# Tail of a first attention layer: a decode unit, two bias rows and the PSUM banks around them put elsewhere

**Trace summary.** How to read it: one execution, slowest core, us unless ns; L and a number is a source line. 1 busy time by engine, 2 the same in 40 slices (tenths; PEclk the granted TensorE clock), 3 DMA queues, 4 the chain that set the end, 5 groups by cost and what they waited for, 6 DMA issues and landing times. The chain is left out here.

```text
span 957.6 us, 16709 instructions
## 1 busy us (share of the span) xinstructions
PE 882.5 (92%) x5373; PEld 516.0 (54%) x5373; DVE 759.9 (79%) x1813; ACT 599.5 (63%) x1410; POOL 668.1 (70%) x831
## 2 busy tenths in 40 slices
PE   6998999999999999999999998779995998879998
PEld 4654556655555655565555565425563554434555
DVE  6868998898899888988888997876888758873232
ACT  5788878868777877788677786355442455424321
POOL 2668898999899998999898897673563522355231
PEclk9999999999999999999999999889997899999999
DMA  9555555543344344444444445400781003400001
GB/s 339 174 114 141 127 115 134 116 78 72 72 84 78 69 76 82 78 70 76 78 71 74 83 77 150 138 1 1 156 147 34 1 1 88 88 23 1 23 22 44
DMA packets 223402, 81.33 MB, mean 85 GB/s; under 512 B 215717, under 2 KB 215897, under 8 KB 222425
## 3 DMA queue, kind: packets, MB, share of 16 engines
q1 hardware_dynamic: 223320, 80.33, 38.2%
HBM read 25.74 MB, written 2.12 MB: 29 GB/s over the span
## 5 line engine op out<-in xcount | busy, mean ns | idle before, releaser
L979 POOL TENSOR_TENSOR parts<-prob,parts 128x512 f16<-128x512 f32 (+3 forms) x256 | 247.1, 984 | 13.2 <-ACT parts L1165 3.1
L973 POOL TENSOR_SCALAR prob<-prob,sinv 128x512 f32<-128x512 f32 (+3 forms) x256 | 154.6, 604 | 64.6 <-DVE sinv L1505 44.3
L1174 ACT ACTIVATE prob<-prob,smin 128x512 f32<-128x512 f32 (+3 forms) x256 | 140.5, 550 | 49.4 <-DVE smin L1486 49.2
L1165 ACT ACTIVATE parts<-prob 128x512 f16<-128x512 f32 (+3 forms) x256 | 119.9, 468 | 59.3 <-POOL prob L973 49.7
L1486 DVE CUSTOM_DVE_ANT_0 prob<-bank,alibi 128x512 f32<-128x512 f32 (+3 forms) x256 | 110.9, 485 | 16.2 <-PE bank L99 10.7
L1888 PE MATMUL bank<-turned,v_hi 128*128 128x128 f16 (+3 forms) x512 | 102.6, 300 | 8.6 <-DMA turned<-parts 8.2
L99 PE MATMUL bank<-hT_hi,wqk_hi 128*128 128x512 f16 x256 | 97.8, 382 | 0.4 <-DVE hT_lo L538 0.3
L99 PE MATMUL bank<-hT_lo,wqk_hi 128*128 128x512 f16 x256 | 97.8, 382 | 0.0
L99 PE MATMUL bank<-hT_hi,wqk_lo 128*128 128x512 f16 x256 | 97.7, 382 | 0.0
L1442 DVE TENSOR_SCALAR onehot<-idx,entry,lutb 128x1072 f16<-128x1072 f16 x116 | 85.4, 777 | 0.0
L1401 DVE SCALAR_TENSOR_TENSOR q_lo<-bank,bcol,q_hi 128x512 f16<-128x512 f32 x64 | 47.9, 748 | 42.5 <-ACT q_hi L1127 42.2
(11 more groups left out here) (304 smaller groups left out, 2378.8 us busy)
## 6 DMA issues: line engine op xcount, KB each, us to landing
turned<-parts SPq DMA_TRANSPOSE x272, 2.9
stage<-in_wqk SPq DMA_DIRECT2D x8, 512.0 KB, 4.2
idx<-in_idx SPq DMA_DIRECT2D x1, 2144.0 KB, 14.4
stage<-in_wv SPq DMA_DIRECT2D x4, 512.0 KB, 5.9
stage<-in_wo SPq DMA_DIRECT2D x4, 512.0 KB, 4.0
gate<-gate_rows SPq DMA_DIRECT2D x4, 512.0 KB, 4.3
entpw<-in_entpw SPq DMA_DIRECT2D x2, 1024.0 KB, 5.5
entwT<-in_entwT SPq DMA_DIRECT2D x2, 1024.0 KB, 7.6
```

Source lines behind the costliest of these rows:

```text
L973: g.tensor_scalar(part, part, sinv[:, t:t + 1], PS, ALU.mult, ALU.mult).then_inc(s_norm, 1)
L979: g.tensor_tensor(prob_part(1, t), prob[:, SOFF[t]:SOFF[t] + (t + 1) * P], prob_part(0, t), ALU.subtract).then_inc(s_plo0, 1)
L1165: act.activation(prob_part(0, t), prob[:, SOFF[t]:SOFF[t] + (t + 1) * P], ACT.Copy).then_inc(s_phi0, 1)
L1174: act.activation(part, part, ACT.Exp, bias=smin[:, t:t + 1], scale=-1.0, accum_out=ssum[:, t:t + 1]).then_inc(s_exp, 1)
```

**Old kernel.**

| what | value |
|---|---|
| time, median of 3 runs | 958.02 us (956.91 to 958.79) |
| the profiled execution: its time, its span | 959.38 us, 957.6 us |
| busy TensorE, VectorE, ScalarE, GpSimd | 92%, 79%, 63%, 70% of the span |
| granted TensorE clock, whole span | 0.973 |
| granted clock 560-600, 600-620, 620-640, 640-660, 660-680 us | 1.00, 0.83, 0.94, 0.81, 1.00 |
| TensorE busy in the same five stretches | 36.21 of 40, then 13.41, 15.33, 17.72 and 17.52 of 20 us |

**Computes.**

```python
# layer 0, feed-forward
amp = sigmoid(x @ amp_w + amp_b)
ph = tanh(x @ ph_w + ph_b) * pi
h = (cos(ph) + sin(ph)) * amp
for l in range(2):
    e = h @ ent_w[l] + ent_b[l]
    h = layer_norm(h + e @ ent_pw[l] + ent_pb[l], ln3_g[l], ln3_b[l])
    t = einsum('bsd,pdf->pbsf', h, path_w[l]) + path_b[l][:, None, None, :]
    mod = cos(phase[l]) + sin(phase[l])
    h = layer_norm(h + sum(t * mod[:, None, None, :], axis=0), ln4_g[l], ln4_b[l])
# layer 1, feed-forward
w = lut[idx]                       # 16 table values: "decode"
out = einsum('bsh,oh->bso', x, w)
```

**Modification.**

- VectorE's second decode unit of step `NSTEP`, chunk 1, is done ahead of the second attention's first projection instead, by the existing `decode_late`.
- The function of ScalarE that made two bias rows is cut in two: the copies with their sums stay where they were, and the subtraction and rounding come between the third batch's sigmoids and tanhs.
- VectorE makes the first two row means ahead of a weight's low half and a wrap instead of behind them.
- The fourth batch's sigmoid products use banks 6 and 7 and its tanh products banks 2 and 3, the other way round than before; so the first two wait for the second batch's reads, and the last two for all of the third's.
- The bias rows of the second pair of stages use bank 7 instead of bank 5, and the waits of `u` 1, 2 and 3 follow from that.

```diff
--- before.py
+++ after.py
@@ -747,7 +747,10 @@
         return bank[4 + i // 2]
 
     def z_bank(b, j):
-        return bank[(0, 1, 2, 3)[j] if b < LASTB else (2, 3, 6, 7)[j]]
+        return bank[(0, 1, 2, 3)[j] if b < LASTB else (6, 7, 2, 3)[j]]
+
+    def row_out(i):
+        return bank[4 if i < 2 else 7][0:1, i % 2 * D:(i % 2 + 1) * D]
 
     b3 = layout(w3.pos[0])
     P3 = BIG
@@ -1228,13 +1231,15 @@
                     gain = WS if i == 0 else gcols[:, gain_col(i) + c:gain_col(i) + c + 1]
                     act.activation(wst_hi[:, i, c, :], wst[i][:, c, :], ACT.Copy, scale=gain).then_inc(s_whi2, 1)
 
-            def bias_row(*two):
+            def bias_copy(*two):
                 act.wait_ge(s_rmm, two[-1] + 1)
                 for i in two:
-                    ps = w_bank(i)[0:1, i % 2 * D:(i % 2 + 1) * D]
                     if i > 1:
                         act.wait_ge(s_rlo, i - 1)
-                    act.activation(wrows[i % 2][:], ps, ACT.Copy, accum_out=rsum[:, i:i + 1]).then_inc(s_rf, 1)
+                    act.activation(wrows[i % 2][:], row_out(i), ACT.Copy, accum_out=rsum[:, i:i + 1]
+                                   ).then_inc(s_rf, 1)
+
+            def bias_hi(*two):
                 for i in two:
                     act.wait_ge(s_rmean, i + 1)
                     act.activation(wrows[i % 2][:], wrows[i % 2][:], ACT.Identity, bias=rmean[:, i:i + 1]
@@ -1265,8 +1270,10 @@
             for c in range(KT):
                 act.wait_ge(s_ltq, c + 1)
                 act.activation(hT_hi[:, c, last_tokens], tq1[:, c, :], ACT.Copy).then_inc(s_lhi, 1)
-            bias_row(0, 1)
-            z_act(2)
+            bias_copy(0, 1)
+            z_act(2, (0,))
+            bias_hi(0, 1)
+            z_act(2, (1,))
             z_act(3)
             act.preload_act_table(ACT.Sin)
             sine(0)
@@ -1291,7 +1298,8 @@
                     act.activation(xn_hi[u % 2][:, t, :], stage_bank(b, t), ACT.Copy, scale=rstd[:, i:i + 1]
                                    ).then_inc(s_xh, 1)
                 if u == 0:
-                    bias_row(2, 3)
+                    bias_copy(2, 3)
+                    bias_hi(2, 3)
                 if WFIRST <= u < WFIRST + WPIECES:
                     j = u - WFIRST
                     act.wait_ge(s_wscaled, j + 1)
@@ -1542,7 +1550,6 @@
                     decode_add(n, m, 1, r)
                 if n == NSTEP:
                     decode_last(0)
-                    decode_last(1)
                 if n == NSTEP + 1:
                     weight_centre(1)
                     weight_centre(3)
@@ -1628,10 +1635,10 @@
             v.wait_ge(s_lhi, 2)
             v.tensor_tensor(hT_lo[:, 1, last_tokens], tq1[:, 1, :], hT_hi[:, 1, last_tokens], ALU.subtract
                             ).then_inc(s_llo, 1)
+            row_mean(0)
+            row_mean(1)
             weight_lo(0)
             wrap(1)
-            row_mean(0)
-            row_mean(1)
             row_lo(0)
             row_lo(1)
             wrap(2)
@@ -1725,6 +1732,7 @@
                     v.tensor_tensor(v1_lo[:, ds(b * TB + 2 * i, 2), :], bank[4 + i][:, :].rearrange(
                         "p (t d) -> p t d", t=2), v1_hi[:, ds(b * TB + 2 * i, 2), :], ALU.subtract
                         ).then_inc(s_plo, 1)
+            decode_late(v, 1)
             projections(0)
             v.wait_ge(s_xb2, B)
             ln2.normalise(v, 1)
@@ -1899,7 +1907,7 @@
                         if 0 < b < LASTB:
                             pe.wait_ge(s_act2, 4 * (b - 1) + 2 * w + f + 1)
                         elif b == LASTB:
-                            pe.wait_ge(s_act2, 4 * LASTB if w == 0 else 4 * (LASTB - 1))
+                            pe.wait_ge(s_act2, 4 * LASTB if w == 1 else 4 * (LASTB - 1))
                         split3(pe, z_bank(b, 2 * w + f)[:, :],
                                [((amph_hi[:, w, c, f * P:(f + 1) * P], amph_lo[:, w, c, f * P:(f + 1) * P]),
                                  (hT_hi[:, c, b * S:(b + 1) * S], hT_lo[:, c, b * S:(b + 1) * S]))
@@ -1908,7 +1916,7 @@
             def stage_row(i):
 
                 l = i // 2
-                out = w_bank(i)[0:1, i % 2 * D:(i % 2 + 1) * D]
+                out = row_out(i)
                 pe.wait_ge(s_wc, weight_done(i))
                 pe.wait_ge(s_browm, 2)
                 terms = []
@@ -1944,6 +1952,7 @@
             for u in range(NU):
                 st, b = stage_of(u)
                 if u == 1:
+                    pe.wait_ge(s_act2, 4 * B)
                     stage_row(2)
                     stage_row(3)
                 if st == 0:
@@ -1953,9 +1962,9 @@
                         pe.wait_ge(s_wlo2, weight_done(0))
                         pe.wait_ge(s_brow[st], 16)
                         pe.wait_ge(s_act2, 4 * LASTB)
-                    if b == 1:
-                        pe.wait_ge(s_act2, 4 * B)
                     if b == 2:
+                        pe.wait_ge(s_rf, 2)
+                    if b == 3:
                         pe.wait_ge(s_rf, 4)
                 else:
                     pe.wait_ge(s_fT[b], 32 * st)
```

**Predicted.** TensorE, busy 92% of the span, gains only in idle and slow-clock stretches: 4.5, 2.6, 7.0 and 2.8 sum to 16.9 us. VectorE's queue, 15.5 us earlier, then sets the pace; at most 0.5 us is paid: 943.0 us, range 939.0 to 949.0.

**After the run.** The edit saved 1.2% of the run time.

The changed kernel takes 947.67 us, the median of 20 runs, beside 959.07 us for the kernel before, also of 20; the ratio is 0.988, with a 95% interval of 0.9857 to 0.9903. That is 11.4 us less, by the interval between 9.3 and 13.7 us. Three of the 20 runs of the changed kernel took 967.5 to 990.1 us at mean granted clocks of 0.958 to 0.927 and are left out of the ratio; the other 17 lie between 943 and 957 us, and their clocks go along with that, from 0.984 down to 0.970. So a single trace tells where time went, but not the last few microseconds of the total. The profiled runs are 959.38 us (clock 0.973) before and 946.26 us (0.982) after, 13.1 us apart.

The account below looks back on a forecast made before the run.

Parts of the forecast that it names:

- the two waits: Tail of the first attention: TensorE idles 4.99 us before the last output product and 6.96 us before the fourth batch's products.
- First wait: Last context's low half, behind VectorE's second decode unit: about 4.5 us come free, plus 2.6 us of slow clock behind it.
- Second wait: Fourth batch's products, behind a late row mean: new order and swapped banks free 7.0 us, plus 2.8 us of slow clock.
- What is kept: VectorE's queue of wraps and sine products moves up by less than TensorE's 16.9 us, an estimated 15.5, then sets the pace.
- The danger that both waits are only handed on to VectorE's queue: Tail: VectorE's queue takes over both waits; with a costly unit at the projections 960.5 us; same 0.03, slower 0.03.
- The unit at the projections: Decode unit returns in a 3.25 us hole before the first projection's low half, costs about as much; at most 0.5 us paid.
- The danger that the prediction named: First projection: the unit takes 5.7 us beside a busy GpSimd, 2.5 us beyond its hole; part of the 960.5 us case.

**Why the prediction was right, and which terms were off.**

The prediction was a faster kernel at 943.0 us, between 939 and 949; it took 947.67 us beside 959.07 us. The direction and the two waits were right. The time lies in the upper half of the range, and the gain was too large in the forecast: 15 us, outside the measured interval of 9.3 to 13.7 us with its middle at 11.4. By the traces it was 14.1 us at the start of the second attention. All times in traces are counted from the output product before the last one of the first attention.

**The main cause** is that TensorE no longer waits twice in the tail of the first attention, and does not lose its full clock after those waits. With the decode unit alone moved, the kernel took 955.41 us beside 960.05 us. With all but that unit changed it took 950.39 us beside 960.05 us. Up to the second attention the traces of these two kernels win 5.4 and 7.7 us, 13.1 together, and the changed kernel wins 14.1. So neither part hides the other, and by the traces they add up to within 1 us. By the medians they come to 4.6 and 9.7 us, more than the 11.4 us of both together, but within the intervals.

**First wait.** The step said that the second decode unit holds the last context's low half for 4.5 us and that the half clock behind it costs 2.6 us, 7.1 in all. Measured: the wait fell from 4.99 to 0.48 us, with the unit alone moved as in the changed kernel, where the first sigmoid came 6.7 us earlier. In the traced run of the changed kernel a transpose by DMA took 0.5 us of it, with 2.06 us of waiting where there were 0.94 and 0.66 before.

**Second wait.** The step said that a row mean queued behind a weight and a wrap costs 7.0 us, and the half clock behind it 2.8 us. Measured: 9.8 us, 16.5 less 6.7. The cause is the mean and not the banks: with only the two row means put earlier, in the kernel before, TensorE's wait fell from 6.96 to 0.87 us, the fourth batch's products took 5.2 us instead of 7.9, and the kernel took 953.8 us beside 960.05 us. The prediction gave order and banks together the credit; the banks and the divided bias rows are worth the last 0.9 us of the wait.

**Clock.** The granted clock in the two stretches was 0.83 and 0.81 before, behind waits of 4.99 and 6.96 us. Without those waits TensorE was granted 1.00 from 600 to 640 us. About 5.2 us of the 16.5 were therefore busy time at the lower of TensorE's two levels, 1.2 GHz in place of 2.4: 2.5 us from the last output product to the first sigmoid (5.3 us, then 2.8), and 2.7 us in the fourth batch's products (7.9 us, then 5.2). Who counts idle time alone misses them. From 640 to 660 us the changed kernel was granted 0.91, behind its new wait of 2.11 us.

**What is kept.** This is the step that failed, in its size. It said that VectorE's queue of wraps and sine products moves up by 15.5 us and then sets the pace. It set the pace, and its first sine product did come 15.4 us earlier (53.5 us after the output product before, 38.1 us after the change). But from there to the weight piece that releases the second pair's bias rows it took 9.2 us in place of 7.4, and the bias rows came 13.6 us earlier. In the kernel before, GpSimd was idle beside the first two sine products. Moved up, they meet the second four of GpSimd's eight products for the second gate. Here are the sine products of three batches in the kernel before, in two groups:

```profile
653.44 1.29 DVE L1610 SCALAR_TENSOR_TENSOR sigm<-tanh,sigm 128x512 f32<-128x512 f32 x2 [0.42 <-ACT tanh L1248]
656.68 3.45 DVE L1610 SCALAR_TENSOR_TENSOR sigm<-tanh,sigm 128x512 f32<-128x512 f32 x4
```

And here are those of the kernel after, with GpSimd's products beside them:

```profile
638.54 2.34 DVE L1617 SCALAR_TENSOR_TENSOR sigm<-tanh,sigm 128x512 f32<-128x512 f32 x2
642.63 4.40 DVE L1617 SCALAR_TENSOR_TENSOR sigm<-tanh,sigm 128x512 f32<-128x512 f32 x4
631.23 6.31 POOL L1064 TENSOR_TENSOR gg<-gate,rows 128x256 f32<-128x256 f32 x4
637.62 4.54 POOL L1068 TENSOR_TENSOR gate<-gate,rows 128x256 f32<-128x256 f32 x4
642.24 1.48 POOL L1073 TENSOR_TENSOR hT_lo<-sigm,hT_hi 128x512 f16<-128x512 f32 x1
```

The six VectorE products take 2.0 us more, and the low half for which TensorE waits 2.11 us starts only when GpSimd's queue is through. With the four later products of GpSimd left out of the changed kernel, the first two sine products took 1.28 us, TensorE began that stage without a wait, and the bias rows came 15.9 us earlier than in the kernel before, close to the forecast 15.5. That settles where 2.3 us went at the bias rows. It does not make them a gain to be had: in that run TensorE met another wait of 1.66 us, was granted a lower clock there (0.83 in place of 0.91 between 640 and 660 us), and reached the second attention 0.9 us later than in the changed kernel. The danger that both waits are only handed on to VectorE's queue came true for 2.9 of TensorE's 16.5 us. The GPSIMD Engine Reference of the Trainium skill, section 8 (Key points), says that GpSimd shares its SBUF interfaces with VectorE, with contention for instructions with two SBUF inputs. By that rule the sine products, which read two tiles in SBUF, can be held up beside GpSimd's; the traces agree, with 2.34 us beside the four gate products against 1.28 us without them.

**The unit at the projections.** The step said that the decode unit costs about as much as the hole of 3.25 us, so that at most 0.5 us is paid. Its duration was wrong and its cost right: it took 8.25 us beside a busy GpSimd. But TensorE does not wait for those low halves at once, and VectorE catches up: with the unit alone moved, the time from the first projection to the transposes behind it was 19.93 us, the same as before. The danger that the prediction named, a unit of 5.7 us paid with 2.5 us beyond its hole, did not come although the unit was longer than that.

What stays open is the rest of the miss. By the traces 13.6 us of the forecast 15 are left at the end of the kernel; the two profiled runs differ by 13.1 us, as the changed one reaches the first attention's last products 0.5 us later, and the medians by 11.4 us. Single runs of the changed kernel spread over more than 10 us with their granted clock, and no run here says where in the kernel, or by what, the clock of a single run falls.

**What to carry to other kernels.**

When an engine idles, follow the wait to the instruction that is queued wrongly: two tiny row means behind a weight and a wrap cost TensorE almost 10 us there, and moving them alone took 7.0 us off the way to the second attention and 6.2 us off the total. Add the slow clock that can follow an idle stretch to its price, and take the durations of what moves up from the neighbours that it will meet and not from those it had. Before pricing a moved piece by the hole it goes into, ask who waits for what stands behind it, and when.

**What was not expected of the hardware.**

A decode addition of 1072 columns took about 0.9 us on average in the kernel before (926 and 896 ns for the two halves) and 2.75 and 2.86 us at the projections, beside GpSimd's products with two inputs; the sine products of VectorE went from 0.64 to 1.17 us each. GpSimd's two products beside the additions ran from 729.97 to 732.51 us and from there to 735.30:

```profile
729.97 5.32 POOL L1105 TENSOR_TENSOR x<-x,xnq 128x1024 f32<-128x1024 f32 x2
```

The two additions ended at 733.09 and 735.87 us, each 0.6 us behind the end of one of those products. The trace shows this order, and no run here varies it.

After a wait of only 1.66 us, in the kernel without GpSimd's four gate products, TensorE ran four small bias products in 1.86 instead of 1.02 us, while it had gone on at full speed after the wait of 2.06 us in the changed kernel's attention and, in the kernel with the row means alone, after one of 0.87 us. So the length of a single wait did not decide it.
